# Graph attention and a normalised adjacency on one core: the sum A + A^T by adding transfers, mask products of 132 columns, another order before the first head

**Profile.** The page is one execution under the profiler, slowest core; times in us unless marked ns, Lnnn a source line. Parts: engine busy times, 40 slices in busy tenths (PEclk is TensorE's granted clock), DMA queues, the critical chain, the costliest instruction groups (busy, mean ns, idle before and its releaser), DMA issues.

```text
span 790.2 us, 30184 instructions
## 1 busy us (share of the span) xinstructions
PE 758.2 (96%) x14102; PEld 559.6 (71%) x14102; DVE 552.5 (70%) x808; ACT 449.0 (57%) x361; POOL 83.4 (11%) x142
## 2 busy tenths in 40 slices
PE   7899589999999999999999999999899999999997
PEld 3345289999999999999999999444344444444443
DVE  3066999999999999999999971599842222254333
ACT  0497895889888898888898860355421111000000
POOL 3044730000000000000000000233300000010111
PEclk9999879999999999999999999999999999999999
DMA  7896211111111112111111010121100000011111
GB/s 288 357 359 214 107 40 53 48 46 45 57 57 44 32 43 57 57 44 41 35 57 57 5 70 5 53 68 57 37 0 1 1 0 1 1 54 40 41 38 43
DMA packets 21755, 52.41 MB, mean 66 GB/s; under 512 B 2368, under 2 KB 3904, under 8 KB 19456
## 3 DMA queue, kind: packets, MB, share of 16 engines
q1 hardware_dynamic: 20928, 49.32, 18.1%
q10 hardware_dynamic: 704, 1.18, 0.4%
HBM read 44.34 MB, written 4.33 MB: 62 GB/s over the span
## 4 chain that ended last, share of the span: by engine, by line
PE 81%; DVE 7%; issue 5%; POOL 5%; DMA 1%; ACT 1%; SPq 0%; ACTq 0%; POOLq 0%; DVEq 0%
PE pb L1095 27%; PE pb L1030 17%; PE pb L1047 16%; PE pb L1045 16%; PE pb L892 2%; PE pb L1065 2%; DVE seq L818 1%; DVE stats L793 1%; DVE rows L805 1%; DVE rows L789 1%; DVE rows L803 1%; POOL vals L327 1%; POOL Wt L320 1%; DMA seq<-in_x_turned 1%; POOL Wt L325 1%
## 5 line engine op out<-in xcount | busy, mean ns | idle before, releaser
L380 ACT ACTIVATE big<-rows,negb 128x2048 int8<-128x2048 f32 x174 | 331.3, 1990 | 0.0
L1047 PE MATMUL pb<-vals,big 128*128 128x66 f16 x4096 | 256.3, 193 | 0.0
L1045 PE MATMUL pb<-vals,big 128*128 128x66 f16 x4096 | 256.2, 192 | 0.0
L1045 PEld LDWEIGHTS pb<-vals,big 128*128 128x128 fp8e4 x4096 | 253.7, 97 | 0.0
L1047 PEld LDWEIGHTS pb<-vals,big 128*128 128x128 fp8e5 x4096 | 253.5, 96 | 0.0
L579 DVE TENSOR_TENSOR big<-big,adjT 128x512 uint32<-128x512 uint32 x240 | 151.6, 682 | 0.8 <-ACT big L380 0.8
L1030 PE MATMUL pb<-vals,adjT 128*128 128x66 f16 x4096 | 134.2, 196 | 0.1
L1030 PEld LDWEIGHTS pb<-vals,adjT 128*128 128x128 fp8e4 x4096 | 132.3, 99 | 0.3 <-issue 0.2
L1095 PE MATMUL pb<-big,S 128*128 128x512 f16 x512 | 112.6, 383 | 2.6 <-ACT big L484 2.6
L1095 PE MATMUL pb<-big,adjT 128*128 128x512 f16 x512 | 110.7, 379 | 0.0
L574 DVE TENSOR_SCALAR big<-rows,negb 128x2048 uint8<-128x2048 f32 x82 | 104.8, 1282 | 0.0
(11 more groups left out here) (111 smaller groups left out, 542.3 us busy)
## 6 DMA issues: line engine op xcount, KB each, us to landing
big<-in_adj_turned SPq DMA_DIRECT2D x16, 1024.0 KB, 7.7
rows<-a_rows SPq DMA_DIRECT2D x60, 256.0 KB, 3.2
vals<-in_x SPq DMA_DIRECT2D x16, 256.0 KB, 2.5
out<-vals SPq DMA_DIRECT2D x16, 256.0 KB, 2.0
seq<-in_x_turned SPq DMA_DIRECT2D x3, 1024.0 KB, 12.3
rows<-in_L_gnn_W_seq SPq DMA_DIRECT2D x4, 256.0 KB, 4.3
rows<-a_rows ACTq DMA_DIRECT2D x4, 256.0 KB, 3.7
S<-adjT SPq DMA_DIRECT2D x1, 1024.0 KB, 5.3
```

Source lines behind the costliest of these rows:

```text
L380: act.activation(masks[:, slot, t, :].bitcast(i8), rows[:, 1 - slot, :], ACT.Sign, bias=negb[:, t, bass.ds(h, 1)], scale=-1.0).then_inc(ac ...
L1045: pe.matmul(bank[:, i * IW:i * IW + VC], mask.bitcast(fp8), vals[:, k, jb, 0:VC], start=False, stop=False, skip_group_check=True)
L1047: last = pe.matmul(bank[:, i * IW:i * IW + VC], mask.bitcast(fp8w), vals[:, k, jb, VC:GC], start=False, stop=(jb == NB - 1), skip_group_ch ...
```

**Starting point.**

- median of three runs: 789.82 us
- profiled execution: 792.02 us, span 790.2 us
- TensorE busy: 758.2 us (96%)
- VectorE busy: 552.5 us (70%)
- ScalarE busy: 449.0 us (57%)
- GpSimd busy: 83.4 us (11%)
- ScalarE compare, L380: 174 of 1990 ns each, 331.3 us busy
- mask products, L1045 and L1047: 4096 each, 512.5 us busy together
- row broadcast, L282: a quarter of it lands 3.2 us after its issue
- chain that ended last: TensorE 81%, VectorE 7%, issue 5%, GpSimd 5%

**Computes.**

```python
# layer 0: attention over the neighbours
seq = (x @ W_seq).reshape(N, H, DH)
score1 = jnp.einsum('nhd,d->hn', seq, a1)
score2 = jnp.einsum('nhd,d->hn', seq, a2)
scores = leaky_relu(score1[:, :, None] + score2[:, None, :], 0.2)
scores = scores + (1.0 - adj)[None, :, :] * -65500.0
attn = softmax(scores, axis=-1)
hidden = einsum('hij,jhd->ihd', attn, seq).reshape(N, D_IN)
x = _layernorm(x + elu(hidden @ W_out + b_out))
# layer 1: S = (A + A^T) / 2 + I, normalised by its row sums
s = (A + A.T) * 0.5 + eye
dinv = where(sum(s, axis=1) > 0, sum(s, axis=1) ** -0.5, 0)
y = A @ (dinv[:, None] * s * dinv[None, :]) @ x
x = _layernorm(x + y)
```

**Modification.**

`S8` is cleared by GpSimd and then gets both terms by transfers from GpSimd's queue that convert fp32 to bytes and add: sixteen blocks of the turned adjacency, and when those have landed, sixteen of the adjacency itself. VectorE shifts the counts by three bits to make them fp8 numbers and adds the diagonal, after the masks of the last head. The adjacency bytes now carry a minus sign, so the negated copy of the values goes. In three of four output blocks of a bank the mask block is loaded once and multiplied with high and low values together, 132 columns; the low part lies in columns of its own and is scaled by ScalarE's copy and added by VectorE. ScalarE's compare is a steep ReLU that saturates in place of a sign. Before the first head ScalarE makes 3 of 16 mask blocks in place of 9, for the second head 15 in place of 11; the x blocks are loaded from ScalarE's queue; seven small matmuls come first on TensorE. The first three output blocks of the first large product are computed together in place of two.

```diff
-NACT0 = 9
+NACT0 = 3
+NACT1 = 15
-QCUTS = [0, 4, 8, 12, 15, NB]
+QCUTS = [0, 4, 8, 12]
@@ sync
-            load_x(0)
...
-            for q in range(1, len(XCUTS) - 1):
-                load_x(q)
+            for q in range(4, len(XCUTS) - 1):
+                load_x(sp, q)
...
-            sp.dma_start(S8[:, 0:KEPT, 3 * CH:], adjT[:, 0:KEPT, 3 * CH:]).then_inc(kept_ok, 16)
-            sp.wait_ge(near_ok, NB)
-            sp.dma_start(S8[:, KEPT:, :], adjT[:, KEPT:, :]).then_inc(kept_ok, 16)
@@ gpsimd
+            pool.memset(S8[:, :, :].rearrange("p b n -> p (b n)").bitcast(fp32), 0.0).then_inc(s_zero, 1)
...
-                first_values(9 * q, j0, j1)
+                first_values(8 * q, j0, j1)
...
+            pool.wait_ge(near_ok, NB)
+            pool.wait_ge(s_zero, 1)
+            for b in range(NB):
+                pool.dma_start(S8[:, b, :], near_v[b], accum_op=ALU.add).then_inc(s_first, 16)
+            pool.wait_ge(s_first, 16 * NB)
+            for b in range(NB):
+                pool.dma_start(S8[:, b, :], adj_v[b], accum_op=ALU.add).then_inc(s_both, 16)
@@ scalar
-                act.activation(masks[:, slot, t, :].bitcast(i8), rows[:, 1 - slot, :], ACT.Sign,
-                               bias=negb[:, t, bass.ds(h, 1)], scale=-1.0).then_inc(act_masked, 1)
+                act.activation(masks[:, slot, t, :].bitcast(i8), rows[:, 1 - slot, :], ACT.Relu,
+                               bias=steepb[:, t, bass.ds(h, 1)], scale=STEEP).then_inc(act_masked, 1)
...
-                act.activation(Rl[:, :, :], sums(k, 2), ACT.Copy, scale=1.0 / VLOW).then_inc(low_ok, 1)
+                act.activation(by_bank(Rl[:, :, :])[:, :, 0:WIDE, :], wide_low(k), ACT.Copy, scale=1.0 / VLOW).then_inc(low_ok, 1)
+                act.activation(by_bank(Rl[:, :, :])[:, :, WIDE, C:VC], last_low(k), ACT.Copy, scale=1.0 / VLOW).then_inc(low_ok, 1)
@@ vector
+            def last_values():
...
-            whole_rows(0, 3)
-            s_outs(4, 16)
-            whole_rows(3, 5)
-            s_outs(16, NU)
-            whole_rows(5, NDVE0)
...
+            whole_rows(0, NDVE0)
+            empties(0)
+            filled(0)
+            last_values()
...
-                    if s == S_AT and 1 <= h <= KEPT:
-                        s_pair(h - 1, 1 - k)
...
+            def lows(heads):
+                dve.wait_ge(scaled_ok, heads)
+                wide = by_bank(Nm[:, :, :])[:, :, 0:WIDE, :]
+                dve.tensor_tensor(wide, wide, by_bank(Rl[:, :, 0:C])[:, :, 0:WIDE, :], ALU.add).then_inc(low_read, 1)
...
+            dve.wait_ge(s_both, 16 * NB)
+            for b in range(NB):
+                s = S8[:, b, :].bitcast(u32)
+                dve.tensor_scalar(s, s, 3, None, ALU.logical_shift_left).then_inc(s_code, 1)
+            diagonal = bass.AP(S8, 0, [[NB * N, P], [N + P, NB], [1, P]]).bitcast(fp8)
+            dve.wait_ge(s_code, NB)
+            dve.tensor_tensor(diagonal, diagonal, ident_s[:, :].unsqueeze(1).broadcast_to((P, NB, P)), ALU.add,
+                              saturate=False).then_inc(s_ok, 1)
             joined(0, H - 1)
@@ tensor
-            turns(0, 4)
...
-                    if g == 0 and 1 <= h <= KEPT:
-                        s_pair(h - 1, 1 - k)
...
-                            pe.matmul(bank[:, i * IW:i * IW + VC], mask.bitcast(fp8), vals[:, k, jb, 0:VC],
-                                      start=False, stop=False, skip_group_check=True)
-                            last = pe.matmul(bank[:, i * IW:i * IW + VC], mask.bitcast(fp8w), vals[:, k, jb, VC:GC],
-                                             start=False, stop=(jb == NB - 1), skip_group_check=True)
+                            if i < WIDE:
+                                last = pe.matmul(bank[:, i * IW:i * IW + GC], mask.bitcast(fp8), vals[:, k, jb, 0:GC],
+                                                 start=False, stop=(jb == NB - 1), skip_group_check=True)
+                            else:
+                                pe.matmul(bank[:, i * IW:i * IW + VC], mask.bitcast(fp8), vals[:, k, jb, 0:VC],
+                                          start=False, stop=False, skip_group_check=True)
+                                last = pe.matmul(bank[:, i * IW:i * IW + VC], mask.bitcast(fp8w), vals[:, k, jb, VC:GC],
+                                                 start=False, stop=(jb == NB - 1), skip_group_check=True)
...
-            two_products(0, S8, z16, 0)
+            together(0, 3, S8, z16, 0)
```

More of the change, by code:

```diff
@@ L15 @@
 GC = 2 * VC
-IW = CH // IPB
+IW = GC
+WIDE = IPB - 1
 NACT = 11
 NDVE = NB - NACT
-NACT0 = 9
+NACT0 = 3
 NDVE0 = NB - NACT0
+NACT1 = 15
+NDVE1 = NB - NACT1
 LOW = 2.0 ** 11
@@ L36 @@
 AX = mybir.AxisListType
-ONE8 = 8.0
-ADJ1 = 2.0 ** -6
+MASK8 = 8.0
+ADJ8 = 136.0
+ADJ1 = -2.0 ** -6
 S_SCALE = 2.0 ** -5
-QCUTS = [0, 4, 8, 12, 15, NB]
+STEEP = 2.0 ** 40
+QCUTS = [0, 4, 8, 12]
 Q = len(QCUTS) - 1
 EARLY = KB - 1
-FIRST = 6
-SEQ_BANK = [0, 1, 3, 4, 5, 6] + [b % 2 for b in range(FIRST, NB)]
+FIRST = 7
+WARM = 7
+SEQ_BANK = [0, 1, 3, 4, 5, 6, 2] + [b % 2 for b in range(FIRST, NB)]
 SUM_BANK, S_BANK, AB_BANK = 2, 3, 7
@@ L47, with build @@
 XCUTS = [0, 1, 2, 4, 8, 12, NB]
[L49 to L56, removed]
+def build(nc, x, x_turned, adj, adj_turned, w_seq, a1, a2, w_out, b_out, out):
     ctx = ExitStack()
@@ L162, in build @@
         near_full = sem("near_full")
-        kept_ok = sem("kept_ok")
-        s_turned = sem("s_turned")
+        s_zero = sem("s_zero")
+        s_code = sem("s_code")
+        s_first = sem("s_first")
+        s_both = sem("s_both")
         s_ok = sem("s_ok")
@@ L385, in late @@
                 act.wait_ge(low_read, heads)
-                act.activation(Rl[:, :, :], sums(k, 2), ACT.Copy, scale=1.0 / VLOW).then_inc(low_ok, 1)
+                act.activation(by_bank(Rl[:, :, :])[:, :, 0:WIDE, :], wide_low(k), ACT.Copy, scale=1.0 / VLOW).then_inc(low_ok, 1)
+                act.activation(by_bank(Rl[:, :, :])[:, :, WIDE, C:VC], last_low(k), ACT.Copy, scale=1.0 / VLOW).then_inc(low_ok, 1)
             def last_late(k, g):
-                blocks = slice(IPB * g, IPB * (g + 1))
                 act.wait_ge(group_done, H * NG + g + 1)
-                act.activation(Rl[:, blocks, :], sums(k, 2)[:, blocks, :], ACT.Copy, scale=1.0 / VLOW).then_inc(low_ok, 1)
-            for b in range(3):
-                near(b)
+                act.activation(by_bank(Rl[:, :, :])[:, g, 0:WIDE, :], wide_low(k)[:, g, :, :], ACT.Copy, scale=1.0 / VLOW).then_inc(low_ok, 1)
+                act.activation(Rl[:, IPB * g + WIDE, C:VC], last_low(k)[:, g, :], ACT.Copy, scale=1.0 / VLOW).then_inc(low_ok, 1)
+            for q in range(4):
+                load_x(act, q)
+            near(0)
+            near(1)
             act.wait_ge(abrow_mm, 4)
             act.activation(abrow, pb[AB_BANK][:, :], ACT.Copy).then_inc(abrow_ok, 1)
+            seq_out(0)
+            seq_out(1)
             act.wait_ge(abrow_ok, 1)
@@ L399, in _ @@
                 act.dma_start(a_dram[:, c * CH:(c + 1) * CH], abrow[2 * H * c:2 * H * c + H, :]).then_inc(arow_out, 16)
-            for b in range(FIRST):
+            near(2)
+            for b in range(2, 7):
                 seq_out(b)
@@ L415, in _ @@
             act.activation(up[:, :, :], Wt[:, :, 0, 0:H], ACT.Exp, scale=ALPHA - 1.0).then_inc(e_ok, 1)
+            near(5)
+            near(6)
+            seq_out(8)
             near(7)
-            seq_out(8)
+            seq_out(9)
             near(8)
+            near(9)
+            seq_out(10)
+            near(10)
             act.wait_ge(rows_in[0], 16 * RQ)
             compare(1, 0, 0)
[L421 to L425, removed]
             near(11)
@@ L434, in _, with head @@
             near(15)
+            compare(1, 2, 0)
             seq_out(14)
-            compare(1, 3, 0)
-            compare(1, 4, 0)
-            seq_out(15)
             act.wait_ge(sums_mm, 4)
             act.activation(sums16, pb[SUM_BANK][:, :], ACT.Copy).then_inc(sums_ok, 1)
-            for t in range(5, NACT0):
+            seq_out(15)
+            for t in range(4, NACT0):
                 compare(1, t, 0)
             act.wait_ge(near_ok, NB)
-            def head(h, k, next_rows):
+            def head(h, k, next_rows, nact=NACT):
                 act.wait_ge(rows_in[(k + 1) % 2], next_rows)
-                for t in range(NACT):
+                for t in range(nact):
                     compare(k, t, h + 1)
             act.wait_ge(group_done, NG)
-            head(0, 0, 16 * RQ)
+            head(0, 0, 16 * RQ, NACT1)
             with act.Fori(0, H // 2 - 1) as hp:
@@ L618, in _ @@
             dve.wait_ge(rows_in[0], 16 * RQ)
-            whole_rows(0, 3)
-            s_outs(4, 16)
-            whole_rows(3, 5)
-            s_outs(16, NU)
-            whole_rows(5, NDVE0)
-            dve.wait_ge(s_ok, NU)
-            dve.wait_ge(kept_ok, 32)
-            for c in range(NG):
+            whole_rows(0, NDVE0)
+            empties(0)
```

(75 more changed lines are left out.)

163 lines of the change are left out of this document (81 added, 82 removed).

**Estimate beforehand.** TensorE was taken to bound the heads, busy 99.89 of 100 us. 790 less 17 to 24 (heads), 10 to 15 (front), 1 to 2 (tail) gave 749 to 762 with transfers hidden; predicted 760 us, range 742 to 795.

**Outcome.** Run time went up by 0.58%.

The changed kernel takes 794.98 us (median of nine runs, 792.31 to 797.14) beside 790.53 us before: a ratio of 1.0058, 95% interval 1.0036 to 1.0081, so 0.6% slower. The 790.53 us are the median of nine runs taken together with these. The profiled execution has a span of 793.8 us.

A forecast was written before the change was run, and what follows sets the result against it.

The forecast's parts named there:

- if the 32 adding transfers stay hidden: Condition of the 749 to 762 us sum: 33.5 MB of reads fit within roughly 380 us of the heads, at 88 GB/s.
- late row broadcasts: In the heads: a few us allowed for lateness, each broadcast being four transfers of 3.2 us in a 23 us head.
- The rival that was named: GpSimd's issue held up, or row quarters 8 us and heads waiting 9 us in some eight: about 820 us; slower 0.17.
- GpSimd's issue would be held up by VectorE: One way to slower: VectorE delays GpSimd's issue of transfers as it did its arithmetic; about 820 us, slower 0.17.
- The wide products: Mask products in the heads: 3072 pairs become one, 56.4 ns for 62.3; 18 us, or 11 if narrow overhead stays.
- The 6 us for the turning matmuls: Inside the heads: the 112 turning matmuls go, at about 55 ns each, another 6 us.
- The front: Before the first head: 36 adds and the turning leave, VectorE gets the last values; start 10 to 15 us earlier.
- The tail after the last mask product: End of the kernel: may give 1 or 2 us.

**Why the prediction was wrong.**

**The main cause.** The change gains 32 us and then loses 36.5 us, because the adding transfers (the 32 that now make the sum A + A^T) slow the delivery of TensorE's instructions, which come by DMA too. Without the transfers the changed kernel takes 758.44 us, with them 794.98, beside 790.53 before. While they are in flight TensorE gets 39.5 instructions per us, one block of 256 in about 6.5 us, where it would use 50.0. Stretches of 66-column products use a block in about 4.1 us (128 at 32 ns) and so stop for up to 2.6 us where a block ends, a multiple of 256 instructions after the stop before. Behind some stops the granted clock is 0.50 for about 3 us, and the mean over five heads is 0.95: of the 29.7 us lost in them 21.0 are stops and 8.7 slower work. With each 132-column mask product split in two of 66 columns, TensorE used 63.3 instructions per us without the transfers and got 39.7 with them, and the transfers cost 54.2 us in place of 36.5. A hold-up that went with the transfers' time alone would have cost the same in both. That it is the loading of instructions is read from this rate, from the stops a multiple of 256 instructions apart, and from the instruction queue: 7 packets of 16.4 KB in 50 us with the transfers under either program, 10 and 12 without. The moment at which a single block arrived was not looked at. What the lower clock costs by itself is not parted from the stops; but the rate was 39.5 at a mean clock of 0.95 and 39.7 at 0.88, so the delivery and not the clock set it.

**The step that failed: "if the 32 adding transfers stay hidden".** The prediction spread 33.5 MB of reads over the 380 us of the heads, 88 GB/s beside the 49 that flowed, and allowed a few us for late row broadcasts. That the transfers could hold up TensorE itself, through its instructions, stands nowhere in its sum: this term was put at nothing without a reason, and it is nearly all of the 36.5 us. The spreading was wrong as well: the transfers were in flight without a pause from 106.6 to about 247 us, and from 110 to 257 us the DMA engines were busy for 0.97 of the time, with 98 GB/s on the page's count, which gives each adding transfer 256 KB though it reads 1 MB (77.89 MB of reads in the whole kernel, 44.34 without them). But full engines are not the whole of it: with one transfer in flight at a time the DMA engines were busy for 0.67 of the time, and the kernel took 796.55 us.

**The rival that was named had the right transfers and mostly the wrong victim.** The prediction's way to a slower kernel said that row quarters would take 8 us in place of 3.2 and that heads would wait 9 us for rows. The quarters took 9 us, and ScalarE did wait 49.8 us in all, 4.9 of which it waits without the transfers too. But with the four quarters of a row issued at once the waits went but for 4.8 us, and the kernel still took 790.15 us: only 5 us were theirs, which is the few us that the prediction allowed. The chain of waits of the changed kernel names the row broadcasts, and for five heads they were no later than TensorE would have been anyhow. That GpSimd's issue would be held up by VectorE did not matter either: the sum was ready by 250 us and VectorE first touches it at 474.5.

**The wide products gain less than predicted.** It took 56.4 ns for one of 132 columns by the 1.4 ns overhead of a 512-column product, and 18 us in all, 11 if the narrow overhead stayed. Measured are 58.5 ns. Without the transfers the kernel with split products is 771.35 - 758.44 = 12.9 us slower than the one with wide products; by the spacing of undisturbed heads, 24.45 and 23.53 us, it is 14.7 us over sixteen. So the term lies between its two bounds, 13 to 15 us, and the overhead of the 512-column product was the wrong one to take.

**The 6 us for the turning matmuls did not come.** Without them and with split products a head of 773 matmuls takes 24.45 us, and one of the kernel before, with some eight turning matmuls more, 24.33 (176.43 to 200.76). A group of 64 adjacency products, which now write and read two separate runs of 33 columns, takes 2.05 us in place of 2.02; that is 16 x 4 x 0.03 = 2 us, and the rest stays open. An undisturbed head fell to 23.5 us, not to 23.1.

**The front was underrated.** The prediction gave 10 to 15 us. The first head starts at 83.8 us, not 101.3, so 17.5 us. It was released by GpSimd before and is released by VectorE now; how much of the gain is the adds taken out and how much the values moved to VectorE, no run parts. The tail after the last mask product went from 297.3 to 293.0 us, 4 us and not 1 or 2. In the kernel without the transfers the sixteen heads take 381.6 us (83.7 to 465.3) and in the kernel before 391.6, 10 us less. 17.6, 10.0 and 4.3 make the 31.9 us between the spans of these two profiles.

**So the sum.** Apart from the transfers the prediction came to 749 to 762, and the kernel without them takes 758.44, though partly by errors that cancel: the front gave more than it was given, the heads less. What was put at a few us was 36.5 us, and it carried the time to the wrong side of no change. That 794.98 still lies in the range, whose top was 795, is luck.

**What to carry to other kernels.**

A transfer that converts or adds is not hidden because its bytes fit into the idle DMA time: ask what else comes by DMA while it is in flight, and TensorE's own instructions were among that here. When TensorE stands for "issue" at even counts of instructions, count instructions per us, and the packets of the instruction queue, with and without the transfers, and look at the granted clock behind the stops; a stretch of short matmuls is hurt first, and fewer, wider matmuls or fewer such transfers helped here, while spreading the transfers out did not. When two engines are late at once, take away one of the waits before believing the chain that names it.

**What the runs showed of the hardware.**

- TensorE's instructions came at about 39.5 per us (one packet of 16.4 KB per 6.5 us) beside the adding transfers, with wide or split products, and at 40.8 per us (2 x 3090 / 151.61) with the transfers in quarter pieces. Without the transfers it took 50.0 and 63.3 per us. With one transfer in flight at a time it was 43.8 (2 x 6028 / 274.98). What sets the 6.5 us is open. The Trainium skill, page DMA: Bandwidth & Descriptors, section Queues, rings and completion order, says that a DMA engine takes turns between its queues, a whole packet at a time. The rows agree in kind, 9 us for a quarter in place of 3.2 and sooner with short pieces; that the spacing of the instruction blocks stayed with short pieces is not explained by it.
- One packet of the instruction queue stood for 256 instructions of TensorE: 84 packets for 21544 instructions, 108 for 27688.
- The same kind of stop stands once beside plain loads: while W_out and b_out come in, at up to 410 GB/s, TensorE stops for 1.84 us in the last head of the kernel without the adding transfers, and for 1.73 us in the changed one. The kernel before shows none beside its own load of them, and no run tests the cause.
- The granted clock was 1.00 while TensorE ran without stops, and 0.50 for about 3 us behind a stop of 2.54 us. Over the stretch with the adding transfers its mean was 0.95 with wide products and 0.88 with split ones.
- Sixteen transfers that read 1 MB each, convert to bytes and add took 70 us together, and 50 us without the adding. With no other in flight, one adding transfer took 8.2 us to land.
- A matmul of 132 columns took 58.5 ns and one of 512 took 214.7 ns at full clock, so the time over the columns (3.5 and 1.4 ns) is not one constant.
